# Reordering the four engines' queues in a one-core kernel of long convolution, layer norm and top-2 experts

## The diff under test

New positions in the queues, nothing new to compute.

The order of calls changes on GpSimd, ScalarE, TensorE and VectorE. Five pairs of expert blocks (`PAIRED`) have their four terms added alternately instead of block by block, and the counts that are waited for follow from the new list `terms_in_order`. GpSimd waits for the first fold instead of all three before it writes on. Runs of calls that are only written out instead of looped are left out below.

```diff
@@ -45,6 +45,7 @@
 RELATIVE_BY_DVE, LOW_BY_DVE = (), (1,)
 ROUNDS = ((0, 4), (4, 2), (6, 2))
 FOLDS = 3
+PAIRED = (1, 3, 6, 10, 12)
 WARM_UP = (12, 1, 24, 1, 1)
 EARLY = 2
...
+        terms_in_order = []
+        for n in range(len(BLOCKS) - 1):
+            if n in PAIRED:
+                terms_in_order += [(n, 0), (n + 1, 0), (n, 1), (n + 1, 1)]
+            elif n - 1 not in PAIRED:
+                terms_in_order += [(n, 0), (n, 1)]
+
+        def term_added(n, e):
+
+            return terms_in_order.index((n, e)) + 1
+
         def added(b, k):
 
-            return 2 * BLOCKS.index((b, k)) + 2
+            return term_added(BLOCKS.index((b, k)), 1)
...
@@ -443,7 +455,7 @@
 
             def leave_memory_to_folds():
 
-                pool.wait_ge(dve_folded, FOLDS)
+                pool.wait_ge(dve_folded, 1)
...
+            products(pool, 17, pool_products_ready)
+            products(pool, 18, pool_products_ready)
+            products(pool, 19, pool_products_ready)
             relative(pool, 0, weights_relative)
-            products(pool, 17, pool_products_ready)
+            products(pool, 20, pool_products_ready)
+            ones()
+            router_relative_rows()
             relative(pool, 1, weights_relative)
-            router_relative_rows()
-            for n in range(18, 22):
-                products(pool, n, pool_products_ready)
+            products(pool, 21, pool_products_ready)
+            weights_low(pool, 0, weights_low_ready)
             products(pool, 23, pool_products_ready)
+            relative(pool, 2, weights_relative)
+            relative(pool, 3, weights_relative)
             products(pool, 24, pool_products_ready)
-            relative(pool, 2, weights_relative)
-            ones()
-            router_low()
-            weights_low(pool, 0, weights_low_ready)
-            weights_low(pool, 2, weights_low_ready)
             products(pool, 26, pool_products_ready)
             products(pool, 28, pool_products_ready)
             scales(2, B, BG)
-            for n in range(29, 32):
-                products(pool, n, pool_products_ready)
-            relative(pool, 3, weights_relative)
+            products(pool, 29, pool_products_ready)
+            products(pool, 30, pool_products_ready)
+            weights_low(pool, 2, weights_low_ready)
+            products(pool, 31, pool_products_ready)
+            router_low()
             relative(pool, 4, weights_relative)
+            add_bias(0)
+            add_bias(1)
             weights_low(pool, 3, weights_low_ready)
-            leave_memory_to_folds()
+            weights_low(pool, 4, weights_low_ready)
+            add_bias(2)
             relative(pool, 5, weights_relative)
             relative(pool, 6, weights_relative)
-            weights_low(pool, 4, weights_low_ready)
+            leave_memory_to_folds()
             weights_low(pool, 5, weights_low_ready)
             relative(pool, 7, weights_relative)
             weights_low(pool, 6, weights_low_ready)
+            weights_low(pool, 7, weights_low_ready)
+            fold(pool, 1, 0, pool_folded)
             scales(3, B + BG, 2)
-            weights_low(pool, 7, weights_low_ready)
-            for i in range(FOLDS):
-                fold(pool, 1, i, pool_folded)
-            for n in range(0, 4):
-                add_bias(n)
+            fold(pool, 1, 1, pool_folded)
+            fold(pool, 1, 2, pool_folded)
             scales(4, B + BG + 2, 2)
-            for n in range(4, 8):
-                add_bias(n)
+            add_bias(3)
+            add_bias(4)
+            add_bias(5)
+            add_bias(6)
+            add_bias(7)
...
             split_weights(0)
             evacuate(qT, (zbank, obank), queries_transposed, 1, 1, act_queries_evacuated)
+            statistics(B + 0)
             split_weights(1)
+            split_weights(2)
+            scale_bias()
+            statistics(B + 1)
+            statistics(B + 2)
             router_high()
-            statistics(B + 0)
-            statistics(B + 1)
-            split_weights(2)
-            statistics(B + 2)
             statistics(B + 3)
-            scale_bias()
-            for n in range(0, 4):
-                normalise(n)
+            normalise(0)
+            normalise(1)
+            normalise(2)
+            normalise(3)
             z_high(0)
             z_high(1)
+            z_high(2)
             split_weights(3)
-            z_high(2)
             z_high(3)
             split_weights(4)
+            route(0)
             activate(0)
             activate(1)
-            route(0)
+            route_gates(0)
             activate(2)
-            route_gates(0)
             activate(3)
+            split_weights(5)
+            split_weights(6)
             activate(4)
-            split_weights(5)
             projection_high()
-            statistics(B + 4)
-            split_weights(6)
             activate(5)
-            statistics(B + 5)
+            split_weights(7)
             activate(6)
             activate(7)
-            split_weights(7)
             activate(8)
             activate(9)
+            statistics(B + 4)
+            activate(10)
+            statistics(B + 5)
+            activate(11)
+            activate(12)
             normalise(4)
+            activate(13)
             normalise(5)
-            for n in range(10, 13):
-                activate(n)
             z_high(4)
             z_high(5)
-            activate(13)
             activate(14)
             mixed(0)
+            activate(15)
             route(1)
...
-            activate(15)
+            mixed(1)
+            statistics(B + 6)
             route_gates(1)
             activate(16)
-            mixed(1)
             activate(17)
             activate(18)
-            statistics(B + 6)
-            activate(19)
             statistics(B + 7)
             mixed(2)
+            activate(19)
...
             queries(2)
+            queries(3)
             convolve(15)
-            queries(3)
             convolve(16)
             convolve(17)
+            convolve(18)
+            convolve(19)
             sum_channels(0)
             sum_channels(1)
-            for n in range(18, 22):
-                convolve(n)
+            convolve(20)
+            convolve(21)
             sum_channels(2)
             sum_channels(3)
-            for n in range(22, 29):
-                convolve(n)
+            convolve(22)
...
+            convolve(29)
             z_transposed(0)
-            convolve(29)
-            convolve(30)
             z_transposed(1)
-            convolve(31)
             z_transposed(2)
             z_transposed(3)
+            convolve(30)
+            convolve(31)
             experts(0, *BLOCKS[0])
+            route_logits(0)
             experts(1, *BLOCKS[1])
-            route_logits(0)
+            route_rows(0)
             experts(2, *BLOCKS[2])
-            route_rows(0)
             experts(3, *BLOCKS[3])
             experts(4, *BLOCKS[4])
+            experts(5, *BLOCKS[5])
+            experts(6, *BLOCKS[6])
...
             sum_channels(4)
             sum_channels(5)
-            for n in range(5, 13):
-                experts(n, *BLOCKS[n])
+            experts(10, *BLOCKS[10])
+            experts(11, *BLOCKS[11])
+            experts(12, *BLOCKS[12])
...
             z_transposed(4)
             z_transposed(5)
-            experts(13, *BLOCKS[13])
-            experts(14, *BLOCKS[14])
             mix_transposed(0)
+            experts(15, *BLOCKS[15])
             route_logits(1)
-            experts(15, *BLOCKS[15])
+            experts(16, *BLOCKS[16])
+            sum_channels(6)
+            mix_transposed(1)
             route_rows(1)
-            experts(16, *BLOCKS[16])
-            mix_transposed(1)
             experts(17, *BLOCKS[17])
-            sum_channels(6)
+            experts(18, *BLOCKS[18])
+            mix_transposed(2)
             sum_channels(7)
-            experts(18, *BLOCKS[18])
             experts(19, *BLOCKS[19])
-            mix_transposed(2)
             project(0)
             experts(20, *BLOCKS[20])
+            project(1)
             experts(21, *BLOCKS[21])
+            experts(22, *BLOCKS[22])
             z_transposed(6)
             z_transposed(7)
-            project(1)
-            experts(22, *BLOCKS[22])
             mix_transposed(3)
-            route_logits(2)
             project(2)
             experts(23, *BLOCKS[23])
+            route_logits(2)
+            experts(24, *BLOCKS[24])
             route_rows(2)
-            for n in range(24, 27):
-                experts(n, *BLOCKS[n])
+            mix_transposed(4)
+            experts(25, *BLOCKS[25])
+            experts(26, *BLOCKS[26])
             project(3)
-            mix_transposed(4)
             experts(27, *BLOCKS[27])
+            mix_transposed(5)
             experts(28, *BLOCKS[28])
-            mix_transposed(5)
```

(294 more changed lines are left out.)

3 lines of the change are left out of this document (removed).

## What the kernel has to compute

```python
x = x + tanh(g_xattn[0]) * xattn(ctx, ctx, layernorm(x), ssm_kernel, D, 8)
x = x + tanh(g_ffn[0]) * ffn(layernorm(x), router_w, router_b, expert_w, expert_b, out_w, out_b)

def xattn(k, v, q, ssm_kernel, D, head_dim):          # k, v, q: (8, 128, 256); 16 heads of 8 channels
    kv = einsum('bhil,bhjl->bijhl', k_, v_)
    y = causal convolution of kv with ssm_kernel (by FFT), length 256
    out = y + kv * D
    return einsum('bijhl,bhil->bjhl', out, q_)        # back to (B, 128, L)

def ffn(x, ...):                                      # 8 experts, 2 chosen for each row
    probs = softmax(x @ router_w + router_b)
    top-2 of probs, divided by their sum -> gates
    expert_out = gelu(x @ expert_w[e] + expert_b[e])
    return (sum over e of gates[e] * expert_out[e]) @ out_w + out_b
```

## Baseline

| what | value |
|---|---|
| time, median of 3 | 110.65 us (110.14 to 112.83) |
| profiled execution | 110.39 us, its span 108.5 us |
| PE (TensorE matmul) busy | 101.5 us, 94% |
| DVE (VectorE) busy | 86.3 us, 80% |
| POOL (GpSimd) busy | 64.7 us, 60% |
| ACT (ScalarE) busy | 59.4 us, 55% |
| chain that ended last | PE 65%, DVE 19%, DMA 4%, ACT 3% |
| granted TensorE clock | 1.0 in every slice |

### Profiler output for the unedited kernel

The page is one execution under the profiler, slowest core; times in us unless marked ns, Lnnn a source line. Parts: engine busy times, 40 slices in busy tenths (PEclk is TensorE's granted clock), DMA queues, the critical chain, the costliest instruction groups (busy, mean ns, idle before and its releaser), DMA issues.

```text
span 108.5 us, 1931 instructions
## 1 busy us (share of the span) xinstructions
PE 101.5 (94%) x572; PEld 86.1 (79%) x572; DVE 86.3 (80%) x302; ACT 59.4 (55%) x153; POOL 64.7 (60%) x85
## 2 busy tenths in 40 slices
PE   3999999999999999999859999999999999999970
PEld 3998888789989988867648788878886878888950
DVE  0167699999998799999899997788958768887850
ACT  4062779276263647743787676447588426352520
POOL 3004999999999999921999999997029100000000
PEclk9999999999999999999999999999999999999999
DMA  2957999647746541020000000000000110111022
GB/s 71 290 135 202 283 368 334 184 140 208 262 132 228 155 157 36 0 83 15 0 3 6 0 0 0 0 0 0 0 0 12 42 48 0 51 41 35 20 70 75
DMA packets 10955, 10.00 MB, mean 92 GB/s; under 512 B 1306, under 2 KB 10946, under 8 KB 10946
## 3 DMA queue, kind: packets, MB, share of 16 engines
q1 hardware_dynamic: 9570, 8.85, 27.1%
q10 hardware_dynamic: 1376, 1.05, 3.3%
HBM read 8.82 MB, written 1.07 MB: 91 GB/s over the span
## 4 chain that ended last, share of the span: by engine, by line
PE 65%; DVE 19%; DMA 4%; ACT 3%; issue 3%; POOL 2%; ACTq 0%; POOLq 0%; DVEq 0%
PE ring L811 11%; PE ring L898 10%; PE ring L900 10%; PE ring L899 10%; PE red L830 7%; PE ring L812 5%; DMA zq_t<-in_x 4%; DVE zq_t L409 4%; DVE zq_t L1081 3%; DVE zq_t L1083 2%; POOL rstd L416 2%; PE zbank L945 2%; PE zbank L947 1%; PE zbank L946 1%; DVE zq_t L1037 1%
## 5 line engine op out<-in xcount | busy, mean ns | idle before, releaser
L640 ACT ACTIVATE ring<-ring 128x512 f32<-128x512 f32 (+1 forms) x32 | 18.2, 567 | 19.4 <-PE ring L900 18.8
L1190 DVE SCALAR_TENSOR_TENSOR mix_t<-ring,ctxT_t,mix_t 128x256 f32<-128x256 f32 x52 | 24.7, 482 | 3.7 <-ACT ring L640 2.3
L898 PE MATMUL ring<-w_hi_t,zT_hi_t 128*128 128x512 f32 x60 | 24.4, 407 | 1.6 <-DVE mix_t L1190 1.6
L900 PE MATMUL ring<-w_hi_t,zT_lo_t 128*128 128x512 f32 x60 | 23.5, 391 | 0.0
L899 PE MATMUL ring<-w_lo_t,zT_hi_t 128*128 128x512 f32 x60 | 23.5, 391 | 0.0
L382 POOL TENSOR_TENSOR kv_t<-ctxT_t 128x320 f32<-128x320 f32 x25 | 20.8, 862 | 0.9 <-DVE q_t L1060 0.9
L811 PE MATMUL ring<-kv_t,toep_t 128*128 128x288 f32 x64 | 21.2, 413 | 0.0
L812 PEld LDWEIGHTS ring<-kv_t,toep_t 128*128 128x128 f32 x64 | 12.2, 190 | 3.4
L898 PEld LDWEIGHTS ring<-w_hi_t,zT_hi_t 128*128 128x128 f32 x60 | 11.3, 188 | 4.1 <-DVE mix_t L1190 2.0
L1081 DVE TENSOR_TENSOR zq_t<-ring,qT_t 128x256 f32<-128x256 f32 x32 | 13.3, 416 | 0.6 <-ACT qT_t L540 0.3
L900 PEld LDWEIGHTS ring<-w_hi_t,zT_lo_t 128*128 128x128 f32 x60 | 11.3, 188 | 2.5
(11 more groups left out here) (147 smaller groups left out, 183.6 us busy)
## 6 DMA issues: line engine op xcount, KB each, us to landing
ctx_t<-in_L_ffn_expert_w SPq DMA_DIRECT2D x8, 256.0 KB, 4.3
toep_t<-kpad_dram SPq DMA_DIRECT2D x3, 512.0 KB, 6.7
x_t<-in_x SPq DMA_DIRECT2D x8, 128.0 KB
out<-x_t SPq DMA_DIRECT2D x8, 128.0 KB
wlast_t<-in_L_ffn_expert_w SPq DMA_DIRECT2D x1, 768.0 KB, 6.1
ctx_t<-in_ctx ACTq DMA_DIRECT2D x2, 256.0 KB, 2.9
zq_t<-in_x ACTq DMA_DIRECT2D x2, 256.0 KB, 4.5
ctx_t<-in_ctx SPq DMA_DIRECT2D x2, 256.0 KB, 4.5
```

Of the source, the lines that this page charges most:

```text
L640: act.activation(y, y, ACT.Gelu_apprx_tanh).then_inc(gelu_ready, 1)
L898: pe.matmul(y, hi, whi, start=(c == 0), stop=False)
L900: last = pe.matmul(y, lo, whi, start=False, stop=(c == C - 1))
L1190: dve.scalar_tensor_tensor(out=acc, in0=block_bank(n)[:, L * e:L * (e + 1)], scalar=gate, in1=acc, op0=ALU.mult, op1=ALU.add).then_inc(mix ...
```

## On the chip

The kernel now needs 1.3% more time.

The changed kernel takes 111.58 us (median of 10; 111.25 to 112.55) against 110.44 us in the same comparison: ratio 1.0126, interval 1.008 to 1.0173. It is slower by 1.1 us by the medians; 109.4 us was predicted. The ratios here are of fast executions alone, while the medians hold a few slow ones too, so that the two can differ by some tenths of a per cent. In the profiled executions the span grew from 108.5 to 109.4 us.

A forecast was written before the change was run, and what follows sets the result against it. TensorE was taken to set the pace nearly everywhere, so the change could only remove its waits: 110.65 - 1.5 + 0.6 - 0.3 = 109.4 us or so, 8 times in 10 between 107.9 and 110.9.

The forecast's parts named there:

- Step 1: Ahead of expert block 5: moving two folds and a residual off VectorE's path nearly closes TensorE's 1.59 us hole, -1.5 us.
- Step 2: Blocks 2 to 6: two folds between accumulations delay the banks TensorE wants, with 0.6 us allowed for short new stalls.
- Step 3: Second routing a block later, choice of experts ahead of accumulation 15, late weight splits: TensorE empty 2 us or more, about 112 us.
- Step 4: Late expert phase: TensorE is dense, 11.00 us busy of 11.00, so nothing is to be won there.
- The smaller terms: Smaller holes: a few tenths; convolution reordering: some tenths either way; five interleaved pairs: up to about 1 us of VectorE.

## Looking back

### Why the prediction was wrong: the path ran through GpSimd

**The main cause.** The changed order opens expert block 5, but it leaves the sums, residuals and statistics of batches 4 and 5 later, and lets GpSimd reach its three channel folds (10 us together: they add up halves of the channels) before those statistics are there. The first fold, 5.56 us, stands ahead of the layer-norm scales in GpSimd's queue, the scales come at 67.3 us of the span though their inputs were ready at 64.8, and TensorE loses 1.83 us between expert blocks 14 and 15. With the fold work on GpSimd taken away and every order kept, the changed kernel took 109.75 us instead of 111.58, and its profiled span fell from 109.4 to 106.7 us.

Read from the starts of the expert blocks, with the work in each set off, the changed kernel is about 1.6 us ahead at block 5, loses 0.6 us by block 14, 1.83 us by block 15 and 0.6 us by block 17, and wins 0.6 us back by block 23. That leaves it 0.88 us behind at block 30, and its span is 0.9 us longer.

**What made GpSimd so late, in part.** The changed order also lets GpSimd write on after VectorE's first fold, where it waited for all three before (its 4.5 us pause). Most of that went again: GpSimd's seven subtractions for the low part of the weights took 12.7 us instead of 9.2, three additions of a bias (2.2 us) now run ahead of its folds too, and its first fold began at 61.6 us instead of 62.3. Two of the seven stood beside VectorE's first fold:

```profile
46.95 2.29 DVE L421 TENSOR_TENSOR zq_t<-zq_t 128x2048 f32<-128x2048 f32 x1
47.03 4.62 POOL L409 TENSOR_TENSOR w_lo_t<-ctx_t,w_hi_t 128x512 fp32r<-128x512 f32 x2
```

By an estimate from these rows, a GpSimd that is 3.5 us earlier would have its first fold (61.64 to 67.20 us) done near 63.7 us, ahead of the statistics at 64.8, and the hole at block 15 should go. No run put that wait back, so this share of the cause isn't shown.

**Step 1, "the hole of 1.6 us ahead of block 5 nearly closes": right in the outcome, wrong in the reason.** Block 5 started 2.01 us earlier, about 0.45 us of it because two sums were moved behind it, and TensorE didn't wait there. The prediction gave this to the two folds of VectorE that were moved away. With those folds cut away in the kernel before, nothing was won (ratio 0.9998, 0.9974 to 1.0022), and the hole was still 1.27 us. With the first logits moved one block forward as well, it was 1.27 us again (ratio 1.004): VectorE waited 1.55 us for the sum of batch 4, which TensorE forms behind block 4, since the residual stands ahead of the first accumulation. So three things hold this block one behind the other: the folds, the logits' rows and that sum. The changed kernel moves all three, and there the hole is gone; the sum moved alone was not run. The page of the profile names only VectorE's accumulation, the last of the chain.

**Step 2, "0.6 us of short new stalls": this term failed.** Its mechanism, VectorE freeing a bank late, cost what was allowed: at block 10 the lead was 1.06 us instead of 1.6. It was all lost there, in one wait. Blocks 5 to 9 took 6.98 us against 7.02 before; the two sums and the wait behind them took 0.99 us, of which the profile calls 0.39 us idle, where four such matmuls took 0.36 us in the kernel before without a wait. What was left out is the price of the late sums, and with it GpSimd: 1.83 us at block 15 and about 0.6 us more by block 17, so that new stalls cost about 3 us and not 0.6. The sum was made from TensorE's and VectorE's rows; GpSimd, busy 60% of the span, has no term in it. In the kernel before, its 4.5 us pause held the relative rows of expert 5 back, but the scales still ran at 59.3 us, ahead of its folds. In the changed order they run behind the first fold.

**Why it isn't cured by one swap.** With the scales ahead of the fold, the hole at block 15 went, but GpSimd waited 3.2 us for the statistics, its folds ended at 76.1 us, and the sum of batch 6 held TensorE for 4.19 us: ratio 1.0494. With that sum, its residual and its statistics two blocks later too, the ratio was 1.0051 (1.0018 to 1.0083). The rest came from a VectorE operation that runs into the folds: the low part of the projection weights took 2.42 us and left a hole of 1.27 us. Moved to where GpSimd stands idle it took 0.68 us, the hole went, and the kernel took 110.24 us, ratio 0.998 (0.9942 to 1.0019). So the changed kernel has two collisions with GpSimd's folds, 1.83 us at block 15 and the lengthened operation (1.93 us), behind which TensorE waits another 0.33 us; the third, at the sum of batch 6, opens once the scales go first. With all three repaired the kernel is as fast as the one before, and no faster.

**Step 3, the strongest way to the other side.** It named the second routing a block later and late weight splits, with 112 us. Its size was near, its mechanism wasn't: ScalarE did wait 7.5 us in all for GpSimd's relative rows ahead of weight splits, yet with GpSimd's folds gone and those waits kept TensorE lost no time there.

**Step 4, "nothing is to be won late in the expert phase":** right; the changed kernel is 0.88 us behind at block 23, with the logits that it does later set off, and 0.88 us behind at block 30, and both have TensorE busy 11.00 us of 11.00 between 88 and 99 us.

**The smaller terms.** "A few tenths" from smaller holes (0.3 us in the sum) did not come in the convolution phase: with the same work done, block 0 started at 44.91 us instead of 44.77. The accumulations of a pair did follow each other at 0.39 us, as forecast.

**What stays open.** The part of the time that lies outside the recorded span is 1.8 us in the middle for the kernel before and for the changed one, but 2.5 us without GpSimd's folds and 2.4 us in the two repaired orders. That takes back some half a microsecond of what the spans show. Single executions of the changed kernel range from 1.8 to 3.1 us, and no run says why.

### What to carry to other kernels

When a change empties a bottleneck's wait, ask which waits stand just behind it, by reading what each of the operations ahead of it in the queue needs; cut a suspect away before you book its length as a gain. Work that is moved later on one engine must be followed through every engine that it feeds: here sum, residual, statistics, scales, layer norm, transposition crossed four engines, and a long operation of a "60% busy" engine stood in the middle. In a queue with long operations, put the short one that others wait for ahead of them, but only once its inputs are due, and move what needs the long ones by as much.

### What the runs showed of the hardware

- In these runs an operation of VectorE with both inputs in SBUF waited for a GpSimd operation. The low part of the projection weights took 0.68 us with GpSimd idle or without its folds, and 1.93 and 2.42 us where it met a fold; in both cases it ended about 0.55 us after a fold ended (73.47 against 72.92 us, and 72.43 against 71.88 us). The accumulations, which read PSUM, stayed at 0.48 us beside the folds. The other way round, one of GpSimd's subtractions for the low weights took 2.28 us beside a fold of VectorE, and two took 4.62 us, instead of 1.3 us each. The Trainium skill, page "SBUF — State Buffer", section "SBUF: two separate sides", says that GpSimd and a VectorE operation with two SBUF inputs share a port pair under an exclusive lock held for a whole instruction, and that the other one blocks; the ends of these operations agree with that.
- With the scales ahead of the first fold TensorE stood still for 4.19 us. After it, the granted clock was 0.55 in the next 3.8 us, and the starts of matmuls of 512 columns lay 0.43 us apart instead of 0.23; one expert block took 1.0 us longer. From 80 us on the clock was 1.00 again. The holes of 0.8 and 0.6 us near 69 and 70 us in the changed kernel left the clock at 1.00. The Trainium skill, page "TensorE: Matmul & The Clock Gate", section "What's actually happening", knows two levels, 1.2 and 2.4 GHz; the spacing, nearly doubled, fits the lower one. So one long hole can cost more than its length, which the forecast for that run left out.
